# Cross attention: half of the output products issued ahead of the first turning, earlier asking for down's pieces, an earlier third SiLU

## The edit

Of the eight heads of the output product of step g-2, four are issued ahead of the first turning, two between the turnings, and two between the mixings (before: none, four, four). Pieces of w_down are asked for ahead of the middle part of w_up, and their squares are summed in steps 12, 14, 16, 18 to 21 (before 12, 14, 18 to 22). SiLU, gating and weighing of the third block stand ahead of later splits of weights on ScalarE and VectorE.

```diff
-    squaring = (12, 14, 18, 19, 20, 21, 22)
+    squaring = (12, 14, 16, 18, 19, 20, 21)
...
-        for i in range(2):
+        for i in range(3):
             moe.load_piece(sp, i)
         sp.wait_ge(proj_psum, 4 * 2 * B)
         moe.load(sp, 0)
         moe.load(sp, 1)
-        moe.load_piece(sp, 2)
+        for i in range(3, moe.PIECES):
+            moe.load_piece(sp, i)
         sp.wait_ge(w_used, 2 * B)
         moe.load(sp, 2)
-        for i in range(3, moe.PIECES):
-            moe.load_piece(sp, i)
...
-        def project_out(g, part_of):
+        def project_out(g, first, n):
...
-            for i in range(part_of * QH // 2, (part_of + 1) * QH // 2):
+            for i in range(first, first + n):
...
+            if g >= 2:
+                project_out(g - 2, 0, 4)
             turn_p(g, 0)
             if g >= 2:
-                project_out(g - 2, 0)
+                project_out(g - 2, 4, 2)
             turn_p(g, 1)
             mix(g, 0)
             if g >= 2:
-                project_out(g - 2, 1)
+                project_out(g - 2, 6, 2)
             mix(g, 1)
...
             k.blocks.weigh(dve, n)
         k.blocks.low(dve, 0)
         moe.scale(dve, moe.at["down", 0])
+        k.blocks.gating(dve, 2)
         add_out(2 * B - 1)
         k.blocks.low(dve, 1)
+        k.blocks.weigh(dve, 2)
...
-            if n > 1:
+            if n > 2:
                 blocks.gating(dve, n)
-                if n > 2:
-                    blocks.low(dve, n - 1)
+                blocks.low(dve, n - 1)
                 blocks.weigh(dve, n)
...
         blocks.high(act, 0)
+        blocks.silu_of(act, 2)
         moe.high_part(act, moe.at["down", 0])
         blocks.high(act, 1)
         for n in range(N):
-            if n > 1:
+            if n > 2:
                 blocks.silu_of(act, n)
-            if n > 2:
                 blocks.high(act, n - 1)
```

More of the change, by code:

```diff
@@ L1981, in mix @@
             last.then_inc(mixed, 1)
-        def project_out(g, part_of):
+        def project_out(g, first, n):
             path, b, half = place(g)
             pe.wait_ge(cq_ready, g + 1)
-            if half == 0 and part_of == 0:
+            if half == 0 and first == 0:
                 wait(pe, added, g // 2)
-            for i in range(part_of * QH // 2, (part_of + 1) * QH // 2):
+            for i in range(first, first + n):
                 for part in range(2):
@@ L1993, in project_out @@
                                      stop=(half == 1 and i == QH - 1 and part == 1))
-            if part_of:
+            if first + n == QH:
                 last.then_inc(w_used, 1)
@@ L2043, in tensor @@
                 moe.logits(pe, 0, g - 26, ps[:, 6, :])
-        project_out(NG - 2, 0)
+        project_out(NG - 2, 0, 4)
         blocks.project(pe, 1, 0)
         blocks.project(pe, 1, 1)
-        project_out(NG - 2, 1)
+        project_out(NG - 2, 4, 4)
         blocks.project(pe, 2, 0)
         blocks.project(pe, 2, 1)
-        project_out(NG - 1, 0)
-        project_out(NG - 1, 1)
+        project_out(NG - 1, 0, QH)
     def vector(dve, link):
```

## The program it belongs to

```python
# fifth: x = x + ...
core = _gqa(q, k, v)                 # softmax(q k^T) v, 16 heads of 128, 8 groups
xout = _gqa(qx, kx, vx)              # the same with keys and values of the context
catq = _div_clamp_fp8(jnp.concatenate([core, xout], -1), proj_smooth)
x = x + jnp.einsum('bsi,oi->bso', catq, wproj) * (proj_in_scale * proj_w_scale)
# sixth
routed = jnp.einsum('enh,ne->nh', jnp.einsum('eni,eih->enh', jax.nn.silu(g) * u, w_down), comb)
shared = jax.nn.silu(h @ sh_gate) * (h @ sh_up) @ sh_down
```

## Baseline

| | |
|---|---|
| median of 3 runs | 1063.38 us (1063.21 to 1065.33) |
| the profiled execution: own time, span | 1063.77 us, 1061.7 us |
| granted TensorE clock, mean | 0.949 |
| busy PE, DVE, ACT, POOL | 910.1, 805.7, 685.1, 519.6 us |

### Profiler output for the unedited kernel

One profiled execution on the slowest core, in us unless ns is written; L12 is line 12 of the kernel. 1 busy time (PEld: TensorE's weight loads), 2 busy tenths in 40 slices (PEclk: granted clock), 3 DMA queues, 4 the chain that ended last, 5 costly groups with the idle time before them and its releaser, 6 DMA issues.

```text
span 1061.7 us, 16111 instructions
## 1 busy us (share of the span) xinstructions
PE 910.1 (86%) x5404; PEld 578.2 (54%) x5420; DVE 805.7 (76%) x1360; ACT 685.1 (65%) x1601; POOL 519.6 (49%) x407
## 2 busy tenths in 40 slices
PE   5888899565667675799999999999999898999998
PEld 3666544242222222566666777777777565656665
DVE  4578789898999998778888777777877766654554
ACT  2656479787899834788777776887776355532232
POOL 4322346351787832667777666667665443400000
PEclk9899899887798998999999999999999999999999
DMA  9832104000000000000000062111002421222221
GB/s 331 328 137 101 59 18 161 9 1 0 0 1 0 1 0 0 1 1 2 1 1 22 23 174 81 40 41 38 1 1 68 149 64 51 71 66 90 68 65 43
DMA packets 36390, 61.32 MB, mean 58 GB/s; under 512 B 5106, under 2 KB 25010, under 8 KB 34772
## 3 DMA queue, kind: packets, MB, share of 16 engines
q1 hardware_dynamic: 36308, 60.30, 17.3%
HBM read 59.17 MB, written 1.12 MB: 57 GB/s over the span
## 4 chain that ended last, share of the span: by engine, by line
PE 46%; DVE 24%; issue 11%; ACT 11%; POOL 5%; DMA 2%; SPq 0%; DVEq 0%; ACTq 0%; POOLq 0%
PE ps L2414 12%; PE ps L2443 6%; ACT ps L2254 5%; DVE arena L1118 4%; PE ps L1978 3%; DVE ps L1114 3%; PE ps L1991 3%; PE ps L451 2%; PE ps L1970 2%; DVE arena L1123 2%; POOL arena L2335 2%; PE ps L1945 1%; PE ps L491 1%; DMA wide<-in_w_down 1%; PE ps L727 1%
## 5 line engine op out<-in xcount | busy, mean ns | idle before, releaser
L2335 POOL TENSOR_TENSOR arena<-arena 128x4 f32<-128x4 f32 x96 | 98.8, 1029 | 44.6 <-DVE arena L2100 41.9
L2246 ACT ACTIVATE arena<-ps,ones 128x512 f32<-128x512 f32 x96 | 68.2, 786 | 60.5 <-PE ps L1952 60.5
L2461 DVE TENSOR_TENSOR arena<-ps,arena 128x512 f32<-128x512 f32 (+1 forms) x56 | 38.7, 691 | 90.2 <-ACT ps L2454 90.2
L2254 ACT ACTIVATE ps<-ps,arena 128x128 f32<-128x128 f32 x256 | 89.3, 365 | 21.5 <-DVE arena L2079 21.5
L2454 ACT ACTIVATE ps<-ps,arena 128x512 f32<-128x512 f32 (+1 forms) x56 | 36.9, 660 | 87.9 <-PE ps L2414 87.6
L2414 PE MATMUL ps<-XT,wide 128*128 128x512 f16 (+1 forms) x384 | 92.3, 379 | 1.1 <-DVE arena L2480 0.9
L2079 DVE TENSOR_REDUCE arena<-ps 128x4 f32<-128x512 f32 x64 | 43.7, 689 | 53.3 <-PE ps L1962 53.3
L2443 PE MATMUL ps<-wide,arena 128*128 128x256 f16 (+1 forms) x672 | 83.0, 274 | 0.1
L1945 PE MATMUL ps<-wide,arena 128*128 128x512 f16 x256 | 66.8, 396 | 13.7 <-ACT arena L2246 7.1
L2443 PEld LDWEIGHTS ps<-wide,arena 128*128 128x128 f16 (+3 forms) x672 | 65.8, 98 | 20.6 <-issue 1.8
L1118 DVE TENSOR_TENSOR_SCAN arena<-arena,ps 128x1024 f32<-128x1024 f32 x32 | 73.2, 2287 | 1.5 <-POOL arena L1257 0.5
(11 more groups left out here) (343 smaller groups left out, 2426.4 us busy)
## 6 DMA issues: line engine op xcount, KB each, us to landing
arena<-comb_rows SPq DMA_DIRECT2D x26, 256.0 KB, 3.1
side<-in_wproj SPq DMA_DIRECT2D x4, 1024.0 KB, 5.4
arena<-in_w_down SPq DMA_DIRECT2D x7, 512.0 KB, 3.9
wide<-in_w_down SPq DMA_DIRECT2D x1, 3584.0 KB, 16.3
side<-in_w_gate SPq DMA_DIRECT2D x1, 3520.0 KB, 18.8
side<-in_w_up SPq DMA_DIRECT2D x1, 3520.0 KB, 12.0
wide<-in_w_gate SPq DMA_DIRECT2D x2, 1728.0 KB, 12.0
side<-in_w_up SPq DMA_DIRECT2D x3, 1024.0 KB, 9.2
```

The costliest lines, as they stand in the source:

```text
L2246: act.activation(flat(turned[g % 2][:, MAXB * j:MAXB * j + MAXB, :]), ps[:, j, :], ACT.Identity, scale=wt[:, 0:1], bias=wt[:, 1:2]).then_i ...
L2254: last = act.activation(ps[:, 4 + t, i * P:(i + 1) * P], ps[:, 4 + t, i * P:(i + 1) * P], ACT.Exp, bias=mx[:, t, i:i + 1], accum_out=den[: ...
L2335: pool.tensor_tensor(rs[:, j, :], var[:, j, :], minus_half[:, j, :], ALU.pow).then_inc(rs_ready, 1)
```

## A guess before measuring

TensorE was taken as nearly always busy in the cross loop, standing before the turnings for VectorE's division. Gains of 3.9, 1.5, 0.3 and 0.6 us less 1 us lost make 5.3 us: 1058.1 us, range 1053.5 to 1062.0.

## Timing with the edit

The edit hardly moved the run time (-0.29%).

The changed kernel takes 1060.55 us (median of 20 runs, 1055.9 to 1062.21) against 1063.32 us (20 runs, 1060.57 to 1066.07): a ratio of 0.9971, with a 95% interval of 0.9961 to 0.9982. That is faster by about 3 us, where the forecast was 5.3 us. The profiled executions' spans are 1061.7 us before and 1058.6 us after, 3.1 us apart.

The account below looks back on a forecast made before the run.

Parts of the forecast that it names:

- the early SiLU: At the experts' start: the earlier SiLU moves up TensorE's 2.90 us stand for the third block's hidden half; 0.6 us gained.
- The worth of a step: Cross loop: four matmuls leave the path behind the second turning, worth about 0.43 us a step.
- nine steps of the first path: First path of the cross loop: nine of 16 steps gain 0.43 us each, 3.9 us.
- the five held by the taking of x: First path: some five steps held by ScalarE's taking of x (2.91 us) and the quantising behind it; no gain.
- five steps with a stand: Second path: perhaps five steps with squares or splits on ScalarE still have a stand; 1.5 us gained.
- the moved square: Second path: moving a square out of the double-loaded step 22 gives about 0.3 us.
- steps that TensorE itself bounds: Later second-path steps: no gain; later first turning and ScalarE copy, mixings with less in front; 1 us lost.
- the way to the other side: Both paths: mixings wait for later copies, 0.2 us in each of 30 steps beyond the gain; 1069 us; slower 0.08.
- The loads: Weight loads in the cross loop: they keep tens of microseconds of slack in either order.

## Looking back

### Why the prediction was right, and where a step of it missed

**The main cause.** TensorE, busy nearly everywhere in the cross loop, stood there for VectorE's division ahead of the turnings (its transposes of the probabilities), and half of the output products, which lay behind that stand, were moved ahead of it. With the order of the products changed alone, steps 2 to 30 of the loop took 363.9 us for 368.4 us, and the kernel took 0.9932 of the time before (0.9911 to 0.9953). The other two parts gave nothing that the times resolve: with only the pieces of w_down asked for earlier and one of their squares moved the ratio was 0.9990 (0.9975 to 1.0006), with only the SiLU, gating and weighing of the third block put early (the early SiLU) 1.0003 (0.9988 to 1.0018). That the time, 1060.55 us, lies in the range forecast, 1053.5 to 1062.0 about 1058.1 us, rests on the products.

The size was less good. Of 5.3 us forecast, 2.8 us came. In the profiles the loop gave 5.1 us where 4.7 us were forecast, with one path under its term and the other over it; the part behind the loop, forecast to give 0.6 us, lost 1.3 us. That the two misses inside the loop nearly cancel, and that the range is wide enough for the third, is luck.

**The worth of a step.** A step runs from one turning of the queries and keys to the next; the first path is self attention, the second the context's. I put four matmuls' issue time, 0.43 us, on each of nine steps of the first path, 3.9 us, and nothing on the five held by the taking of x (ScalarE's scaling of the next x, 2.91 us). The first path's steps gave 3.2 us. Steps 13 to 15 and, in the second path, 20 to 22 gave 0.44 to 0.46 us each, the full price. Of the held steps, four (4, 6, 8, 10) gave 0.08 us together, as argued, and step 2 gave 0.35 us. But five of the nine steps (3, 5, 7, 9, 11) gave only 0.28 us each, and step 12 gave 0.01 us: the nine gave 2.8 us, not 3.9 us. There VectorE has no time left. In the five, its quantising of the mixed heads falls on GpSimd's addition for the next x, and one operation of it that elsewhere takes 0.43 us takes over 2 us; the first maximum of the next scores comes behind it without a pause. In the kernel before, for a turning that started at 540.12 us, the timeline has

```profile
540.71 2.12 POOL L2309 TENSOR_TENSOR arena<-arena 128x1024 f32<-128x1024 bf16 x1
541.05 2.07 DVE L2124 TENSOR_SCALAR arena<-arena 128x1024 bf16<-128x1024 bf16 x1
...
543.96 0.68 DVE L2079 TENSOR_REDUCE arena<-ps 128x4 f32<-128x512 f32 x1
```

and in the changed kernel, for the same turning at 539.55 us and the addition from 540.57 to 542.88 us,

```profile
540.94 2.23 DVE L1851 TENSOR_SCALAR arena<-arena 128x1024 uint16<-128x1024 uint16 x1
...
543.55 0.68 DVE L2079 TENSOR_REDUCE arena<-ps 128x4 f32<-128x512 f32 x1
```

so the maximum comes 4.00 us behind the turning, not 3.84 us, and the 0.16 us are taken from the 0.44 us. In step 12 the maximum comes 4.14 us behind the turning, not 3.72 us (580.34 less 576.20, 581.08 less 577.36), and nothing is left; there the quantising lies beside GpSimd's rounding of x. The exponentials and the division hang on that maximum. I had counted the taking of x on ScalarE as a holder, and not GpSimd's work on x, which VectorE waits out.

**The second path.** I put 1.5 us on five steps with a stand, 0.3 us on the moved square and 1 us of loss on steps that TensorE itself bounds, 0.8 us together. It gave 1.9 us: 3.3 us gained and 1.4 us lost. The loss did not spread over the steps: it lies in steps 26 and 27, which took 13.18 and 13.81 us for 12.60 and 13.01 us. There ScalarE makes two copies for the router between its copies of the two groups' probabilities, which the mixings (the products with the values) wait for. With the first turning later, all of them come later: in step 27 the first copy starts 10.16 us behind the last turning of queries and keys (767.74 less 757.58), before 9.29 us (771.47 less 762.18). The changed kernel's timeline:

```profile
768.81 0.59 ACT L1687 COPY XN<-ps 128x512 f32<-128x512 f32 x1
...
769.27 0.61 ACT L1688 CAST XT<-ps 128x512 f16<-128x512 f32 x1
...
769.75 0.62 ACT L2264 COPY arena<-ps 128x512 f32<-128x512 f32 x1
...
770.42 1.13 PE L1977 MATMUL ps<-arena 128*128 128x256 f32 x4 [0.47 <-ACT arena L2264]
```

The mixing of the second group waits for the copy. In the kernel before, with eight matmuls between the mixings, it did not:

```profile
773.48 0.62 ACT L2262 COPY arena<-ps 128x512 f32<-128x512 f32 x1
...
774.32 1.03 PE L1978 MATMUL ps<-arena 128*128 128x256 f32 x4
```

This is the way to the other side that I had named, mixings that wait for the later copies; it came in two steps and not in all. The steps are the same with the products changed alone, so it is the products' price.

**The step that failed: the early SiLU.** I counted 0.6 us gained at the experts' start, where TensorE stood 2.90 us. It is a loss in the trace. In the changed kernel the stand was 3.61 us in both profiles of it, and 3.62 us with the early SiLU alone; it was 2.90 us without it, and 2.96 us with the SiLU left early on ScalarE and only VectorE's order put back. I had looked at ScalarE, whose splits still precede the fourth SiLU, and not at VectorE: gating and weighing of the third block now stand ahead of the variance of the second half, GpSimd's root and its splits start 0.65 us later than with VectorE's order put back, and the scaling that must precede ScalarE's split and the fourth SiLU waits 1.64 us for them. Against the last turning of the loop, block 4 (counted from 0) starts its gate projection 0.39 us earlier than in the kernel before, and its up projection 0.32 us later (31.21 us behind the turning, not 30.89); so the stand between them grows by 0.71 us. ScalarE's part of the move was a gain, though a smaller one than forecast: with VectorE's order put back the up projection starts 30.56 us behind the turning, 0.3 us earlier than before.

**What the clock makes of it.** Put beside each other on one chip, the changed kernel took 1060.47 us and the one with VectorE's order put back 1056.85 us; without the early SiLU the time was 0.9924 of the time before (0.9899 to 0.9949), with it 0.9971 and 0.9970. These 3.6 to 5 us are more than what the traces show as fixed: the stand ends 31.2 us behind the last turning in all three profiles with the changed order on VectorE, 30.9 us without the early SiLU, 30.6 us with only VectorE's order put back. The traces show a second part. At that stand TensorE's granted clock falls to 0.50 for some microseconds in some executions. From the stand's end to block 3's down product it took 5.63 us in the two profiles in which the clock stayed up (the products alone, and the changed kernel without the early SiLU); 7.29 to 7.31 us in the three in which it fell behind the stand (the kernel before, the pieces alone, the early SiLU alone); and 8.18 to 8.51 us in the three in which it fell while TensorE still stood (the changed kernel twice, and VectorE's order put back). The stand's length does not sort these: 3.62 us went with 7.31 us, 2.96 us with 8.51 us, and 2.90 us with 5.63 us as well as 7.30 us. Between profiles in which the clock fell in the same part of the stand, VectorE's early order costs 0.35 to 0.43 us from the last turning to the end (249.32 and 249.38 against 248.97 us; 248.51 against 248.08 us).

The Trainium skill, in "TensorE: Matmul & The Clock Gate", Part 1, says that a clock gate is set by how busy the engine has recently been. The trace agrees in part: in six of the eight profiles the clock fell at this stand, and nowhere else from there to TensorE's last matmul, but in two it stayed up. In all three profiles with a stand of 3.6 us it fell, of the five with 2.90 to 2.96 us in three. That it falls less often, or for a shorter time, without the early SiLU would fit the times; but the clock stretch by stretch is there for one execution of each run only, so this is not shown, and the early SiLU's price beyond about 0.4 us stays open. Nor is it shown why the kernel before fell with a stand behind which the one with the products alone did not.

**The loads.** With the pieces asked for earlier and one square moved, and nothing else, the time was 0.9990 (0.9975 to 1.0006) of before, so the new order of the loads cost nothing that these runs resolve, as forecast. The loop gained 0.5 us net in the two steps where the moved square stood and stands.

### What to carry to other kernels

When an engine with a fixed order waits for another whose chain it cannot shorten, move independent work from behind the wait to ahead of it: the worth here was the issue time of what moved (0.44 us a step), at most the stand, and less where the chain had a second holder (0.28 us, and 0.01 us). Look at what then follows the wait with less in front of it: where a third engine had extra work, the filler was needed there (0.6 and 0.8 us lost in two steps). And before work is put earlier on an engine, ask what on that engine comes later by it: here the SiLU on ScalarE came earlier for nothing, as VectorE's gating and weighing, moved with it, held up what the next SiLU needed.

### What the runs showed of the hardware that was not expected

VectorE's scaling of 128x512 took 0.48 us where it ran alone, and 1.36 us where it started beside GpSimd's splits (835.82 us, the splits running from 834.63 to 836.89 us); a quantising operation of 0.43 us took 2.07 us beside a GpSimd addition of 2.12 us. The Trainium skill, in "SBUF — State Buffer", "SBUF: two separate sides", says that certain VectorE operations and GpSimd contend for a shared pair of ports, which is an exclusive lock: whichever operation starts first holds it for its whole instruction, and the other blocks. The trace agrees in this, as the scaling ended 0.3 us behind the splits, and the operation 0.3 us behind the addition, each of which had started first.

The granted clock behind one and the same stand of 2.90 us was 0.56 over 3 us in one profile and 1.00 in another, with the same matmuls just ahead of it: for this reason alone the way from the stand to block 3's down product differed by 1.7 us (7.30 and 5.63 us) between the two profiles. And the clock can fall within such a stand: with VectorE's order put back it was granted at 1.00 in the first 2.0 us of a stand of 2.96 us and at 0.50 in the last 0.9 us.
